# Layer norms over the feature axis: centring by one product, square read from PSUM, bias moved to ScalarE

**Profile.** How to read it: one execution, slowest core, us unless ns; L and a number is a source line. 1 busy time by engine, 2 the same in 40 slices (tenths; PEclk the granted TensorE clock), 3 DMA queues, 4 the chain that set the end, 5 groups by cost and what they waited for, 6 DMA issues and landing times.

```text
span 1945.5 us, 42200 instructions
## 1 busy us (share of the span) xinstructions
PE 1621.7 (83%) x17249; PEld 1097.3 (56%) x17249; DVE 1255.0 (65%) x2361; ACT 968.0 (50%) x1729; POOL 761.1 (39%) x1082
## 2 busy tenths in 40 slices
PE   3005576999767899989999889999987999999999
PEld 1002254676545666656666656666663677667576
DVE  6847684212866788868888778888853666666311
ACT  1034133332235567656666566666654666666332
POOL 0000020100247666766776657766740333334000
PEclk7556798899888999999999999999998999999999
DMA  3000002010033343433433343343311000000111
GB/s 108 20 4 0 3 1 62 22 33 14 1 113 98 98 117 102 124 81 105 118 103 102 101 102 101 117 109 89 96 35 43 2 1 1 1 2 1 33 33 33
DMA packets 73661, 113.33 MB, mean 58 GB/s; under 512 B 15942, under 2 KB 36012, under 8 KB 73438
## 3 DMA queue, kind: packets, MB, share of 16 engines
q1 hardware_dynamic: 72654, 110.40, 20.6%
q10 hardware_dynamic: 816, 0.24, 0.1%
HBM read 83.95 MB, written 27.50 MB: 57 GB/s over the span
## 4 chain that ended last, share of the span: by engine, by line
PE 60%; DVE 27%; issue 6%; ACT 4%; DVEq 1%; DMA 1%; POOL 0%; ACTq 0%; POOLq 0%; SPq 0%
PE PS L1385 7%; PE PS L1115 6%; PE PS L1106 6%; PE PS L2089 4%; PE PS L2043 3%; PE PS L1634 3%; PE PS L2068 3%; DVE st_t L1428 3%; DVE st_ss L1433 3%; PE PS L1514 2%; DVE st_r L1420 2%; PE PS L1493 2%; PE PS L1586 2%; PE PS L1733 2%; DVE al_hist L459 2%
## 5 line engine op out<-in xcount | busy, mean ns | idle before, releaser
L1462 POOL TENSOR_TENSOR st_r<-st_r,st_t 128x512 f32<-128x512 f32 x192 | 243.6, 1274 | 205.8 <-DVE st_t L1428 205.8
L1385 PE MATMUL PS<-st_wqkv,st_xs 128*128 128x512 f32 x576 | 304.8, 614 | 12.5 <-DVE st_t L1428 8.0
L2174 POOL TENSOR_SCALAR la_p<-la_p,la_rden 128x589 f32<-128x589 f32 x64 | 112.7, 1761 | 245.8 <-DVE la_rden L2193 245.8
L1479 POOL TENSOR_TENSOR st_r<-st_r,st_gy 128x512 f32<-128x512 f32 x192 | 195.1, 1047 | 3.8
L1420 DVE TENSOR_TENSOR st_r<-PS,st_rot 128x512 f32<-128x512 f32 x192 | 129.3, 673 | 99.0 <-ACT st_sqh L1404 98.4
L2187 DVE TENSOR_REDUCE la_nmx<-PS 128x1 f32<-128x589 f32 x128 | 92.7, 766 | 91.8 <-PE PS L2051 91.8
L2149 ACT ACTIVATE la_p<-PS,la_nmx 128x589 f32<-128x589 f32 x128 | 95.0, 747 | 106.6 <-DVE la_nmx L2187 106.6
L1174 ACT ACTIVATE m_h<-PS 128x512 f32<-128x512 f32 x128 | 76.1, 597 | 140.8 <-PE PS L1106 140.8
L1404 ACT ACTIVATE st_sqh<-PS 128x512 f32<-128x512 f32 x192 | 114.4, 596 | 57.4 <-PE PS L1385 56.3
L1199 DVE SCALAR_TENSOR_TENSOR m_y<-PS,m_g,m_y 128x128 f32<-128x128 f32 x112 | 31.5, 345 | 161.0 <-PE PS L1115 161.0
L1428 DVE TENSOR_TENSOR st_t<-PS,st_rot 128x512 f32<-128x512 f32 x192 | 130.6, 680 | 0.0
(11 more groups left out here) (313 smaller groups left out, 3487.4 us busy)
## 6 DMA issues: line engine op xcount, KB each, us to landing
st_v_out<-st_v SPq DMA_DIRECT2D x48, 512.0 KB, 2.6
st_vv<-st_v_out SPq DMA_DIRECT2D x96, 256.0 KB, 4.2
st_vv<-st_v_out SPq DMA_DIRECT2D x96, 192.0 KB, 4.5
st_wqkv<-in_st_wqkv SPq DMA_DIRECT2D x18, 512.0 KB, 5.7
m_w<-in_m_w SPq DMA_DIRECT2D x32, 256.0 KB, 3.1
st_vv<-st_v_out SPq DMA_DIRECT2D x72, 64.0 KB, 1.9
st_wo<-in_st_wo SPq DMA_DIRECT2D x6, 512.0 KB
st_w<-in_st_w SPq DMA_DIRECT2D x6, 341.0 KB
```

The source lines that it names most:

```text
L1385: pe.matmul(PS[:, 2 + m % 2, :], self.xs[:, b, P * t:P * t + P], self.wqkv[:, l % 2, k, 512 * half:512 * half + 512], start=True, stop=Tru ...
L1462: pool.tensor_tensor(r, r, self.t2[:, c % 2, :], ALU.add).then_inc(self.added, 1)
L1479: pool.tensor_tensor(r, r, y[:, 8 * c:8 * c + 8].unsqueeze(2).broadcast_to([P, 8, D2]), ALU.mult)\
L2174: pool.tensor_scalar(self.p[:, v % 2, 0, :], self.p[:, v % 2, 0, :], self.rden[:, v % 4, 0:1], None, ALU.mult).then_inc(self.scaled0, 1)
```

**Old kernel.**

- time, median of 3: 1956.83 us (1955.41 to 1961.53)
- the profiled execution's own time: 1947.39 us
- its span: 1945.5 us
- mean granted clock of TensorE: 0.923
- busy PE, DVE, ACT, POOL: 1621.7, 1255.0, 968.0, 761.1 us
- chain that ended last: PE 60%, DVE 27%, issue 6%, ACT 4%

**Reference program.**

```python
def _layernorm(x, axis=-1, eps=1e-05):
    m = jnp.mean(x, axis=axis, keepdims=True)
    v = jnp.var(x, axis=axis, keepdims=True)
    return (x - m) / jnp.sqrt(v + eps)
...
def _ln(x, w, b):
    mu = jnp.mean(x, -1, keepdims=True)
    var = jnp.var(x, -1, keepdims=True)
    return (x - mu) * jax.lax.rsqrt(var + EPS) * w + b
```

**Patch.** The constant matrix of the first product becomes `centre` (identity minus 1/128), so that the product is x minus its mean. ScalarE squares it straight from PSUM. VectorE copies it into `xc` in SBUF behind the square (`dve_keep`). The variance columns go to bank 5, no longer to the first half's bank. Where there are weight and bias, VectorE applies the reciprocal and the weight in one operation, and ScalarE adds the bias to the result in place. `centre` moves to the part of the constants that is loaded first. The small norm of the context counts its product on another semaphore.

```diff
--- before.py
+++ after.py
@@ -147,9 +147,9 @@
 
 
 
-        def __init__(self, tag, parts=(0, 1), banks=(6, 7), chain=None):
-            self.parts, self.banks, self.chain = parts, banks, chain or order
-            self.mean_ready = sem(tag + "_mean_ready")
+        def __init__(self, tag, parts=(0, 1)):
+            self.parts = parts
+            self.scaled = sem(tag + "_scaled")
             self.centred = sem(tag + "_centred")
             self.squared = sem(tag + "_squared")
             self.var_ready = sem(tag + "_var_ready")
@@ -167,26 +167,31 @@
         BLOCKS = S // P
 
         PLAIN = (5, 4)
-
-        def pe(self, pe, src, src_ready, plain=False):
+        VAR = 5
+
+        def pe_mean(self, pe, b, src, src_ready, banks):
+            if src_ready is not None:
+                pe.wait_ge(src_ready, n("pe", src_ready))
+            pe.matmul(PS[:, banks[b], :], const("centre"), src[:, b, :], start=True, stop=True)\
+              .then_inc(self.centred, 1)
+
+        def pe(self, pe, src, src_ready, plain=False, banks=(6, 7), made=0):
+
             self.uses["pe"] = self.uses.get("pe", 0) + 1
-            for b in self.parts:
-                if src_ready is not None:
-                    pe.wait_ge(src_ready, n("pe", src_ready))
-                pe.matmul(PS[:, self.banks[b], :], const("mean"), src[:, b, :], start=True, stop=True)\
-                  .then_inc(self.mean_ready, 1)
+            for b in self.parts[made:]:
+                self.pe_mean(pe, b, src, src_ready, banks)
             for b in self.parts:
                 pe.wait_ge(self.squared, n("pe", self.squared))
                 for j in range(self.BLOCKS):
                     at = self.BLOCKS * b + j
-                    mm = pe.matmul(PS[:, self.banks[self.parts[0]], at:at + 1], sq[:, b, P * j:P * j + P],
+                    mm = pe.matmul(PS[:, self.VAR, at:at + 1], sq[:, b, P * j:P * j + P],
                                    const("mean")[:, 0:1], start=True, stop=True)
             mm.then_inc(self.var_ready, 1)
             pe.wait_ge(self.rstd_ready, n("pe", self.rstd_ready))
             for b in self.parts:
                 for j in range(self.BLOCKS):
                     at = self.BLOCKS * b + j
-                    mm = pe.transpose(PS[:, self.banks[b], P * j:P * j + P],
+                    mm = pe.transpose(PS[:, banks[b], P * j:P * j + P],
                                       rstd[:, 2, at:at + 1].broadcast_to([P, P]), ident)
                 mm.then_inc(self.spread_ready, 1)
             for b in self.parts if plain else ():
@@ -196,40 +201,43 @@
                                       rstd[:, 3, at:at + 1].broadcast_to([P, P]), ident)
                 mm.then_inc(self.spread_ready, 1)
 
-        def act(self, act, twice=False):
+        def act(self, act, twice=False, beta=None, dst=None, banks=(6, 7)):
             self.uses["act"] = self.uses.get("act", 0) + 1
             act.activation(root[:, :], const("eps"), ACT.Sqrt)
             for b in self.parts:
                 act.wait_ge(self.centred, n("act", self.centred))
-                act.activation(sq[:, b, :], xc[:, b, :], ACT.Square).then_inc(self.squared, 1)
+                act.activation(sq[:, b, :], PS[:, banks[b], :], ACT.Square).then_inc(self.squared, 1)
             act.wait_ge(self.var_ready, n("act", self.var_ready))
-            var = PS[:, self.banks[self.parts[0]], 0:B * self.BLOCKS]
+            var = PS[:, self.VAR, 0:B * self.BLOCKS]
             if twice:
                 act.activation(rstd[:, 0, :], var, ACT.Sqrt, bias=const("eps2"), scale=1.0 + EPS)
                 act.activation(rstd[:, 1, :], var, ACT.Sqrt, bias=const("eps")).then_inc(self.std_ready, 1)
             else:
                 act.activation(rstd[:, 0, :], var, ACT.Sqrt, bias=const("eps")).then_inc(self.std_ready, 1)
-
-        def dve(self, dve, src, dst, gamma=None, beta=None, twice=False, plain=None):
+            for b in self.parts if beta is not None else ():
+                act.wait_ge(self.scaled, n("act", self.scaled))
+                act.activation(dst[:, b, :], dst[:, b, :], ACT.Identity, bias=beta).then_inc(self.normed, 1)
+
+        def dve_keep(self, dve, b, banks):
+
+            dve.wait_ge(self.squared, n("dve", self.squared))
+            dve.tensor_copy(xc[:, b, :], PS[:, banks[b], :])
+
+        def dve(self, dve, dst, gamma=None, twice=False, plain=None, banks=(6, 7), made=0):
             self.uses["dve"] = self.uses.get("dve", 0) + 1
-            c = self.chain
-            for b in self.parts:
-                dve.wait_ge(self.mean_ready, n("dve", self.mean_ready))
-                dve.tensor_tensor(xc[:, b, :], src[:, b, :], PS[:, self.banks[b], :], ALU.subtract)\
-                   .then_inc(self.centred, 1)
+            for b in self.parts[made:]:
+                self.dve_keep(dve, b, banks)
             dve.wait_ge(self.std_ready, n("dve", self.std_ready))
             k = 2 if twice else 1
             dve.reciprocal(rstd[:, 2:2 + k, :], rstd[:, 0:k, :]).then_inc(self.rstd_ready, 1)
             for b in self.parts:
                 dve.wait_ge(self.spread_ready, n("dve", self.spread_ready))
                 if gamma is None:
-                    dve.tensor_tensor(dst[:, b, :], xc[:, b, :], PS[:, self.banks[b], :], ALU.mult)\
+                    dve.tensor_tensor(dst[:, b, :], xc[:, b, :], PS[:, banks[b], :], ALU.mult)\
                        .then_inc(self.normed, 1)
                 else:
-                    c.link(dve, dve.tensor_tensor(dst[:, b, :], xc[:, b, :], PS[:, self.banks[b], :],
-                                                  ALU.mult))
-                    dve.tensor_scalar(dst[:, b, :], dst[:, b, :], gamma, beta, ALU.mult, ALU.add)\
-                       .then_inc(self.normed, 1)
+                    dve.scalar_tensor_tensor(dst[:, b, :], xc[:, b, :], gamma, PS[:, banks[b], :], ALU.mult, ALU.mult)\
+                       .then_inc(self.scaled, 1)
             for b in self.parts if plain is not None else ():
                 dve.wait_ge(self.spread_ready, n("dve", self.spread_ready))
                 dve.tensor_tensor(plain[:, b, :], xc[:, b, :], PS[:, self.PLAIN[b], :], ALU.mult)\
@@ -392,7 +400,7 @@
                   .then_inc(self.sum_ready, 1)
 
         def ctx_pe(self, pe):
-            pe.matmul(PS[:, 6, 0:B * KC], const("mean"), ctxT[:, :], start=True, stop=True).then_inc(norm.mean_ready, 1)
+            pe.matmul(PS[:, 6, 0:B * KC], const("mean"), ctxT[:, :], start=True, stop=True).then_inc(self.prod_ready, 1)
             pe.wait_ge(norm.squared, n("pe", norm.squared))
             pe.matmul(PS[:, 6, 256:256 + B * KC], const("mean"), self.c1[:, :], start=True, stop=True)\
               .then_inc(norm.var_ready, 1)
@@ -403,9 +411,10 @@
                .then_inc(norm.std_ready, 1)
 
         def ctx_dve(self, dve):
-            dve.wait_ge(norm.mean_ready, n("dve", norm.mean_ready))
+            dve.wait_ge(self.prod_ready, B + 1)
             order.link(dve, dve.tensor_tensor(self.c0[:, :], ctxT[:, :], PS[:, 6, 0:B * KC], ALU.subtract))
             dve.tensor_tensor(self.c1[:, :], self.c0[:, :], self.c0[:, :], ALU.mult).then_inc(norm.squared, 1)
+            n("dve", norm.squared)
 
         def ctx_out_dve(self, dve):
             dve.wait_ge(norm.std_ready, n("dve", norm.std_ready))
@@ -962,7 +971,7 @@
             act.wait_ge(self.centred, 1)
             act.activation(self.s[:, :, :], self.s[:, :, :], ACT.Exp, scale=float(1.0 / np.sqrt(np.float32(DH))))\
                .then_inc(self.exps, 1)
-            norm.act(act)
+            norm.act(act, beta=column("pa_ln2b"), dst=xn)
 
         def dve(self, dve):
             dve.wait_ge(self.q_ready, 1)
@@ -987,7 +996,7 @@
                 dve.wait_ge(self.out_prod, b + 1)
                 dve.tensor_tensor(self.h2[:, b, :], self.h0[:, b, :], PS[:, b, :], ALU.add).then_inc(self.h2_ready, 1)
             dve.wait_ge(self.h2_ready, 2)
-            norm.dve(dve, self.h2, xn, column("pa_ln2w"), column("pa_ln2b"))
+            norm.dve(dve, xn, column("pa_ln2w"))
 
 
     class Experts:
@@ -2307,7 +2316,7 @@
         quantised.act(act)
         norm.act(act)
         attend1.act(act)
-        norm.act(act, twice=True)
+        norm.act(act, twice=True, beta=column("pa_ln1b"), dst=xn)
         attend2.kv_act(act, 3)
         pair.act(act)
         experts1.act(act)
@@ -2315,9 +2324,9 @@
         attend2.act(act)
         norm.act(act)
         stack.act(act)
-        norm.act(act, twice=True)
+        norm.act(act, twice=True, beta=column("la_b2"), dst=xn)
         latents.act(act)
-        norm.act(act, twice=True)
+        norm.act(act, twice=True, beta=column("m3_b"), dst=xn)
         experts3.act(act)
 
     @block.tensor
@@ -2346,22 +2355,22 @@
     def _(dve):
         align.strips_dve(dve)
         dve.wait_ge(loaded, 16 * LOADS)
-        norm.dve(dve, x, xn)
+        norm.dve(dve, xn)
         align.dve(dve)
-        norm.dve(dve, x, xn)
```

(15 more changed lines are left out.)

**Estimate beforehand.** Each of nine norms stands alone between stages, so its chain is the path. Shorter chains 4.3 us plus weight and bias 0.8 minus costs 0.6 gave 4.5 us less: 1952.3 us, range 1946.5 to 1957.5.

**Effect.** The kernel needs nearly the same time, 0.46% less.

The changed kernel took 1949.04 us, the kernel before 1956.88 us (medians of 20 runs each). The ratio is 0.9954, with an interval of 0.9939 to 0.9969. In a later set of runs on one chip the two stood at 1949.05 and 1958.04 us, 0.9953 (0.9931 to 0.9975). So the change makes the kernel about 0.46% faster, 9 us by the ratio (7.8 us by the two medians of the first set).

The account below looks back on a forecast made before the run.

Parts of the forecast that it names:

- no change: Whole kernel: time within 0.3% of the kernel before, chance 0.51, against 0.38 for faster and 0.11 for slower.
- The term for the stretch up to the variance: Mean product to variance products, nine norms: these begin 0.54 us sooner, after TensorE's second-half product; 4.9 us, taken as 4.3.
- The spread: Behind the roots and reciprocal in each norm: on the chain, with no gain in its own time forecast.
- The low clock: Earlier norms at a lower clock: they gain less, as the second product lasts longer; 4.9 us cut to 4.3.
- The copies are hidden: VectorE's copies behind the square: taken as 0.69 us, they fit under the 1.96 us of the variance products.
- Weight and bias: Behind the spread in four norms: fused product (0.69 us) and ScalarE's bias (0.63) save 0.2 us each, 0.8 together.
- The larger first load: Kernel start: 64 KB more in the first load costs about 0.3 us.
- ScalarE's work behind the bias in the pair attention: First norm of the pair attention: what waits behind the bias on ScalarE's queue costs about 0.3 us.
- The table load: Next table load on ScalarE (1.28 us): moves behind the bias, but the router's products cover most of it.

Follow-up runs that it names:

- front alone: Kernel before with centring by one product, square from PSUM, copy behind it and bank 5; scale and bias stay two VectorE operations: 1959.68 us (1.0), again 1956.96 us (0.9989).

**Why the prediction was right, and where its terms were off.**

The forecast was 4.5 us less, 1952.3 us in a range of 1946.5 to 1957.5, from norms whose chain gets shorter. Measured were 1949.04 against 1956.88 us, a ratio of 0.9954 (0.9939 to 0.9969). Direction and range held, the size was half of the 9 us that the ratio gives, and the chances leaned to no change (0.51). The mechanism was right inside the norms. That the time followed it was partly luck, as the sum took all stages between the norms as fixed, and they are not (below).

**The main cause.** VectorE's subtraction stood between the mean product and the square, and the change took it off: in the last norm the variance products began 1.82 us after the mean products' start, before it was 2.57 us. The nine norms together fell from 79.4 to 70.2 us in the profiled executions (72.3 in a second profile of the changed kernel), which is near the size of the measured gain. In the two stretches of context attention and the stage behind the second pair norm together it gave nothing back: 0.7 us less than before in the first profile, 1.7 less in the second. All stages together were 11.3 and 9.0 us longer than in the trace of the kernel before, but that trace is of an execution 9.5 us under its kernel's median, so that they come out within 2 us of those of an average execution (an estimate, if the norms of that one are as long). The test by putting it back: with VectorE's copy put ahead of the square and all the rest of the change kept, the kernel took 1958.52 us against 1958.41 (ratio 0.9998), and the norms 82.0 us. So the gain needs this order. The order with the product by `centre` is not enough by itself, as the kernel with weight and bias left as they were shows further down.

**The term for the stretch up to the variance.** The prediction gave each norm 0.54 us here, as it let the variance products wait for TensorE's second mean product, and cut the sum to 4.3 us for lower clocks. The products didn't wait so long: they began at 1818.20, as the first half's square was done, 0.16 us before the second product's modelled end. The late norms gained 0.75 us each up to the end of the variance, the nine together 6.5 us in the first profile of the changed kernel and 4.9 in the second, in which one norm ran at a granted clock of 0.50. Here the step was mis-sized by 2.2 and 0.6 us.

**The spread.** The prediction left its time as it was. In the last norm VectorE could start on the first half 0.68 us after the spread began, and 1.15 us before, as the clock fell at about 1822 in both kernels and the changed one had started its spread at 1820.95, the one before at 1822.05. That is 0.47 of the 1.49 us that this norm lost.

**The low clock.** That a norm at a lower clock gains less was right, and more strongly than forecast: with every norm run four times, a norm at a granted clock of 0.50 took 10.38 us in the old form and 10.28 in the new, for TensorE's mean products (3.78 us) and variance products (3.33 and 3.22 us) then fill the stretch alone. At a clock near 1 the same norm took 7.56 and 6.81 us. That is one reason why four times the norms made only 7 us between the two forms: 13 of the 27 repeats ran at 0.50 throughout, and all 36 passes were 20.1 us shorter, not 37. The other is that the stretches between the groups of norms were 18.4 us longer in the trace of the new form. With each norm done once, six of the nine took 4.5 to 5.1 us up to the variance in the old form and 3.8 to 4.3 in the new, as at the higher level; the first, second and fifth took 6.3 to 7.0 and 5.7 to 6.4.

**The copies are hidden, as forecast.** They took 0.69 us each, at 1818.18 and 1819.03, and the roots wait until 1820.18 for the variance.

**Weight and bias.** For the fused product and ScalarE's bias, 0.2 us were forecast in each of the four norms that have them. In the last one the stretch from the first product with the spread to the last write of `xn` fell from 2.45 to 2.17 us, 0.28 us. The fused product costs 0.75 us and not 0.69, the bias 0.72 and not 0.63, but the second half's product could start right behind the first, as the spread ran at the higher clock (1.09 us and not 1.97 for its eight products). With these pieces alone in the kernel before, the time was 0.9986 (0.9962 to 1.0011) of it: nothing certain.

**The costs.** The larger first load, forecast at 0.3 us, can't be told from chance: the first mean product began at 5.17 and 5.41 us in two profiles, before at 5.13. Nor is the 0.3 us seen for ScalarE's work behind the bias in the pair attention: the stretch between its two norms took 20.38 and 21.07 us, before 20.57. The table load moved behind the bias as forecast, starts at 1823.81, and lies under the router's products (2.30 us from 1823.85).

**What the prediction left out.** It added up the chains and took the stages as fixed. They are not: their lengths go with the granted clock inside them, and that differed between kernels whose stages are the same. With the centring, the square and the copy changed but weight and bias left on VectorE, the norms were 5.7 us (in a second profile 8.5 us) shorter, and the time was 1.0000 (0.9981 to 1.0018) and 0.9989 (0.9966 to 1.0012) of the kernel before. In both of its profiles the first context attention took 77.6 us and not 75.6, the stage after the second pair norm 128.1 and not 127.4, the second context attention 81.5 and not 78.0, at granted clocks of 0.89, 0.94 and 0.86 in place of 0.93, 0.95 and 0.88. That is 6.2 us given back. The whole change has the same front, and its first context attention took 77.6 us in one profile and 75.9 in the other, but the second took 76.2 and 76.1 us at 0.91 and 0.93, less than before. So part of the difference between 0.9953 and 0.9989 is a matter of where the clock falls, and the two parts of the change, measured alone at -0.0 to -0.1% (centring and copy) and -0.1% (weight and bias), do not add up to the whole's -0.5% by their medians, though their intervals (each some 0.2% to either side) leave room for that. The whole change and its front alone ran 12 times each on one chip, with medians of 1949.05 and 1956.96 us. The 7.9 us between them are clear of the noise: drawn anew from those runs, 95% of the differences lie between 2 and 10 us.

The Trainium skill, "TensorE: Matmul & The Clock Gate", Part 1, says that the engine's default state is throttled and activity releases it, at 1.2 or 2.4 GHz and nothing between. The traces agree: with each norm done four times, 13 of 27 repeats ran at 0.50, the lower level, and in the last norm, in whose chain TensorE waits for VectorE and ScalarE between its products, the granted clock stood at 1.00 until about 1822 us and at 0.50 behind that, in both kernels.

**What stays open.** Why the clock falls at one place in the second context attention with the front alone and at another with the whole change is not explained by any run here; that the clock and the length move together is shown. Nor is it settled whether the six-layer stack is slower behind the shorter norm: it took 918.9 us before, 925.6 and 925.5 changed, but 930.5 with weight and bias alone changed. The execution with 918.9 us was 9.5 us under its kernel's median and that with 930.5 was 9.2 over its own, so the stack's length also goes with chance. With each norm done four times it took 906.8 us in the old form and 917.3 in the new, one profile each. The last stage took 119.9 us before and 123.9 in both profiles of the changed kernel, as the clock came back later behind the last norm. One kernel (the centring, the square and the copy changed alone) showed both, 119.8 us in one profile and 123.6 in another.

**What to carry to other kernels.**

In a chain product, elementwise pass, next product, ask which pass the next engine really needs: what only has to be kept can be copied behind it. The gain is read from the late engine's start (here 2.57 to 1.82 us), and only at the clock at which that stretch runs; where TensorE runs at the lower level and fills the stretch itself, the pass was hidden already. A gain of some tenths of a microsecond per place is settled by many runs on one chip and by putting single pieces back. The spans of two profiled executions don't settle it, as one execution can lie 9 us off the median, and the stages behind a shorter chain can give its gain back to the clock.

**What the hardware showed that was not expected.**

- The same norm took 6.81 us at a granted clock of 1.00 and 10.28 us at 0.50, more than four times the gain that the change made in it.
- Over 29 runs of the kernel before on one chip, time rose by 0.44 us for each microsecond that TensorE spent at the lower level (worked out from each run's span and mean granted clock, with levels of 1 and 0.5; the points scatter, with a correlation of 0.7). The changed kernel had 310.9 us there on average over 32 runs, the kernel before 317.5 over 52, the kernel with only the centring, the square and the copy changed 322.3 over 24: an estimate of 2.9 of the 9 us for the changed kernel, at 0.44 us each.
- ScalarE's square of 128x512 took 597 ns from PSUM and 629 ns from SBUF. The Trainium skill, "VectorE: DVE Perf Modes", in its section on the TRN2 errata, has a cycle table in which ScalarE's fixed part is 172 cycles from PSUM and 224 from SBUF. At the 1.2 GHz of that table this is an estimate of 43 ns between them, where the traces show 32.
